# Issuing half of a matrix load from ScalarE's queue instead of SyncE's

## The chip, the cores and the metric

The kernel runs on one core of a Trainium2 chip. The metric is the device time of one execution in microseconds (us). A core has five engines that run their own instruction streams and meet at semaphores: TensorE (PE in the rows, with PEld for its weight loads), VectorE (DVE), ScalarE (ACT), GpSimd (POOL) and SyncE (SP). A transfer between main memory and the on-chip buffers is issued by an instruction in one engine's stream; from there on the core's 16 DMA engines move the data. Reading a number from memory into an engine's register (`TENSOR_LOAD` in the rows) is also an instruction of the stream.

## The reference

For each of 16 batch elements an index picks one of 100 matrices T, and the result is x plus the picked matrix times x, all 512 x 512 in fp32.

```python
Tb = T[fwd_steps - 1]                        # 16 matrices, picked by itok
return x + jnp.einsum('bij,bjk->bik', Tb, x)
```

## The kernel before, in words

The batch elements are worked through one after the other, with two slots for most buffers (`s` is 0 or 1), so that element b+1 is prepared while element b is multiplied. "Stage b" below is the code that an engine runs for one element; there is no scheduler: each engine's order is the order of the program text, and semaphores hold it back.

What is done for one element:

- SyncE reads its index (`picked`, line 132: two dependent `TENSOR_LOAD`s and some register instructions), and issues one transfer of x (1 MB), four transfers of T (256 KB each, one for each group of 32 partitions, `load_T`, line 141; each is cut into pieces of 512 bytes), and later one store of the result (1 MB). `reload(b, s)` waits until the slot's last readers are done: for x until VectorE has taken its rest of the old x, for T until VectorE has transposed the old T.
- VectorE transposes T in four quarters r = 0 to 3 (line 294) and adds the identity to each (line 307), so that the product contains x itself. It takes the rounding rests: `Tt_lo` of a quarter of T (line 320) and `x_lo` of a half of x (line 313). Its order is: transpose 0, identity 0, transpose 1, `Tt_lo` 0, identity 1, `x_lo` of half 0, transpose 2, `Tt_lo` 1, identity 2, `x_lo` of half 1, transpose 3, `Tt_lo` 2, identity 3, `Tt_lo` 3.
- ScalarE rounds x to `x_hi` (two halves, line 244) and each transposed quarter of T to `Tt_hi` (line 249), and copies the finished sums from the accumulators to `y_sb` (`take`, line 254). In stage b its order is: `x_hi` half 0 of element b+1, `Tt_hi` 1 of b+1, take 0 of b, `x_hi` half 1, `Tt_hi` 2, take 1, `Tt_hi` 3, take 2, `Tt_hi` 0 of element b+2, take 3.
- TensorE makes 48 products for each element: hi times hi, hi times lo and lo times hi.

A `Tt_lo` needs the `Tt_hi` of the same quarter, an `x_lo` the `x_hi` of the same half, a `Tt_hi` the quarter with its identity added. So VectorE and ScalarE wait for each other several times in a stage. VectorE waits for all four transfers of an element's T (`T_loaded`, line 326) ahead of transpose 0.

The start is written out: ScalarE issues the first half of x 0, SyncE everything else. The first 128 rows of T 0 come by a transfer of their own and are transposed on TensorE.

Of the kernel before, what the change touches and what calls it, by code (L numbers as in the profile page):

```python
# [35 lines left out]
G = P // BLK  # L36


def cond_resid_kernel(nc: bass.Bass, x: bass.AP, itok: bass.AP, T: bass.AP, out: bass.AP):
    B, D, _ = x.shape  # L40
    K = T.shape[0]

    C = D // P
# [3 lines left out]
    HALVES = 2  # L47
    HC = C // HALVES
    SLOTS = 2
    assert B % SLOTS == 0 and B > 2 * SLOTS and D == G * C * BLK and C == G and C % HALVES == 0  # L50


    TURNS = (B - SLOTS) // SLOTS
    RELOAD_TURNS = (B - 4) // SLOTS

# [3 lines left out]
    T_cols = T.rearrange("t (h a) (g n) -> t g a h n", a=BLK, g=G)  # L59
# [3 lines left out]
    def lanes(g):  # L63
        return slice(g * BLK, (g + 1) * BLK)

    def halves(half):
        return slice(half * HC, (half + 1) * HC)

    ctx = ExitStack()
    with ctx:  # L70
        def sb(name, shape, dt):
            return ctx.enter_context(nc.sbuf_tensor(name, shape, dt))

        def sem(name):
            return ctx.enter_context(nc.semaphore(name))

        identity = sb("identity", [P, P], F32)
        x_sb = [sb(f"x_sb{s}", [P, C, D], F32) for s in range(SLOTS)]

        T_sb = [sb(f"T_sb{s}", [P, D // BLK, C * BLK], F32) for s in range(SLOTS)]  # L80

        Tt_sb = sb("Tt_sb", [P, C, C, P], F32)
        x_hi = [sb(f"x_hi{s}", [P, C, D], F32R) for s in range(SLOTS)]
        x_lo = [sb(f"x_lo{s}", [P, C, D], F32R) for s in range(SLOTS)]
# [14 lines left out]
        T_loaded = [sem(f"T_loaded{s}") for s in range(SLOTS)]  # L99
# [18 lines left out]
        def load_x0(engine, half, loaded):  # L118
            engine.dma_start(x_sb[0][:, halves(half)], x_rows[0, :, halves(half)]).then_inc(loaded, 16)

        block = ctx.enter_context(nc.Block())

        @block.gpsimd
        def _(pool):
            nc.gpsimd.memset(identity[:], 0.0).then_inc(zeroed, 1)
            pool.wait_ge(zeroed, 1)
            nc.gpsimd.affine_select(out=identity[:], in_=identity[:], compare_op=ALU.not_equal, fill=1.0,  # L127
                                    base=0, pattern=[[-1, P]], channel_multiplier=1).then_inc(identity_ready, 1)

        @block.sync  # L130
        def _(sp):
            def picked(b):

                t = sp.value_load(itok[bass.ds(b, 1)].rearrange("(a n) -> a n", a=1), min_val=1 - K, max_val=K)  # L134
                return bass.ds((t + (K - 1)) % K, 1)

            def load_x(b, s):
                sp.dma_start(x_sb[s][:], x_rows[bass.ds(b, 1)].rearrange("o p c k -> (o p) c k")
                             ).then_inc(x_loaded[s], 16)

            def load_T(t, s):
                for g in range(G):
                    sp.dma_start(T_sb[s][lanes(g)], T_cols[t, g].rearrange("o a h n -> (o a) h n")  # L143
                                 ).then_inc(T_loaded[s], 16)

            def store(b, s):

                sp.wait_ge(y_ready, (b + 1) * C)
                sp.dma_start(out_rows[bass.ds(b, 1)].rearrange("o m r k -> (o m) r k"), y_sb[s][:]
                             ).then_inc(y_stored[s], 16)  # L150

            def reload(b, s):

                t = picked(b)

                sp.wait_ge(x_lo_ready, (b - 1) * HALVES)
                load_x(b, s)

                sp.wait_ge(transposed, (b - 1) * C - 1)
                load_T(t, s)  # L160


            t = picked(0)
            sp.dma_start(T0_rows[:], T[t, 0:P].rearrange("o m j -> (o m) j")).then_inc(T0_loaded, 16)
            load_x0(sp, 1, x_loaded[0])
            for g in range(G):
                sp.dma_start(T_sb[0][lanes(g), C:], T_cols[t, g, :, C:].rearrange("o a h n -> (o a) h n")  # L167
                             ).then_inc(T_loaded[0], 16)
            load_x(1, 1)
            load_T(picked(1), 1)  # L170
            reload(2, 0)
            with sp.Fori(0, RELOAD_TURNS) as turn:
                for s in range(SLOTS):
                    b = turn * SLOTS + s
                    reload(b + 3, 1 - s)
                    store(b, s)
            reload(B - 1, 1)
            store(B - 4, 0)
            store(B - 3, 1)
            store(B - 2, 0)  # L180

            for r in range(C):
                sp.wait_ge(y_ready, (B - 1) * C + r + 1)
                sp.dma_start(out_rows[B - 1, :, r], y_sb[1][:, r]).then_inc(y_stored[1], 16)

            sp.wait_ge(y_stored[0], MOVED * B // SLOTS)
            sp.wait_ge(y_stored[1], MOVED * (B // SLOTS - 1 + C))
# [52 lines left out]
        @block.scalar  # L240
        def _(act):
            def round_x(s, half):
                cs = halves(half)
                nc.scalar.copy(x_hi[s][:, cs], x_sb[s][:, cs]).then_inc(x_hi_ready, 1)  # L244

            def round_T(b, s, r, from_sb=True):

                act.wait_ge(Tt_ready, b * C + r + 1)  # L248
                nc.scalar.copy(Tt_hi[s][:, r], Tt_sb[:, r] if from_sb else Tt0_ps).then_inc(Tt_hi_ready, 1)  # L249

            def take(b, s, r):

                act.wait_ge(multiplied, b * C + r + 1)
                nc.scalar.copy(y_sb[s][:, r], acc_ps[s][r][:]).then_inc(y_ready, 1)  # L254

            def stage(b, s, loads, stores, ahead):

                act.wait_ge(x_loaded[1 - s], MOVED * loads)  # L260
                if stores is not None:

                    act.wait_ge(y_stored[s], MOVED * stores)
                for r in range(C):
                    if r < HALVES:
                        round_x(1 - s, r)
                    if r < C - 1:
                        round_T(b + 1, 1 - s, r + 1)
                    elif ahead:
                        round_T(b + 2, s, 0)  # L270
                    take(b, s, r)

            load_x0(act, 0, x0_begun)
            act.wait_ge(x0_begun, MOVED)
            round_x(0, 0)
            round_T(0, 0, 0, from_sb=False)
            for r in range(1, C):
                round_T(0, 0, r)
            round_T(1, 1, 0)
            for s in range(SLOTS):  # L280
                stage(s, s, 1 + s, None, True)
            with act.Fori(1, TURNS) as turn:  # L282
                for s in range(SLOTS):
                    stage(turn * SLOTS + s, s, turn + 1 + s, turn, True)
            stage(B - 2, 0, TURNS + 1, TURNS, False)
            act.wait_ge(y_stored[1], MOVED * TURNS)
            for r in range(C):
                take(B - 1, 1, r)

        @block.vector  # L290
        def _(dve):
# [6 lines left out]
            def add_identity(b, r):  # L298


                dve.wait_ge(transposed, b * C + r)
                block = Tt_sb[lanes(r), r]
                partitions, (chunk, _), column = block.ap
                diagonal = bass.AP(tensor=block.tensor, offset=block.offset,
                                   ap=[partitions, [chunk + column[0], C], [C * column[0], BLK]])
                eye = identity[lanes(r), r * BLK:(r + 1) * BLK].unsqueeze(1).to_broadcast([BLK, C, BLK])
                nc.vector.tensor_tensor(diagonal, diagonal, eye, ALU.add).then_inc(Tt_ready, 1)  # L307
# [73 lines left out]
```

## Time and profile before

| what | value |
|---|---|
| runs shown | 205.07, 203.05, 202.55 us; median 203.05 us |
| profiled execution | span 204.8 us; no other time of this execution is given, so the span stands for its own time |
| busy share of the span | PE 93%, DVE 81%, ACT 49% |
| chain that ended last | DVE 44%, issue 22%, ACT 16%, SP's queue 6%, DMA 6%, PE 4% |
| bytes moved | 50.38 MB at a mean of 246 GB/s |

A busy TensorE here is one whose matmuls overlap each other in the pipeline, and its ends are modelled: 93% says that it is rarely without work, not that it sets the pace. What sets the pace is read from the waits and from the chain. In the chain, "issue" is time in which an engine waited for nothing that the profile shows.

### The profile page before, as it was taken

Reading aid. Unit: us, or ns where it says so; the run is one execution under the profiler, and the core shown is the slowest. Engines: PE = TensorE matmul, PEld = TensorE weight load, DVE = VectorE, ACT = ScalarE, POOL = GpSimd, SP = SyncE. Lnnn points to the kernel's source line nnn. Section 1 sums busy time; section 2 is a strip of 40 time slices with the busy share of each in tenths; the row PEclk is TensorE's granted clock in tenths of the full one; section 3 lists DMA queues with packets and bytes.
Section 4 is the critical chain, followed back from the end, with each engine's and each line's share of the span. In section 5 each row is a group of like instructions: output and inputs, shape, how many; then the busy total and the mean of one; then the engine's idle time right before and its main releaser. Section 6 shows DMA issues by size and latency. Waiting matters only on the chain.

```text
span 204.8 us, 2792 instructions
## 1 busy us (share of the span) xinstructions
PE 189.5 (93%) x796; PEld 150.1 (73%) x796; DVE 166.5 (81%) x224; ACT 100.8 (49%) x160; POOL 0.7 (0%) x6
## 2 busy tenths in 40 slices
PE   7559968999899999999999999999999999999993
PEld 6346836878688787878787787878787887878782
DVE  0249398998989898998989898989989898989910
ACT  3202173635637374636547274736456373746361
POOL 1000000000000000000000000000000000000000
PEclk9757979999999999999999999999999999999999
DMA  3999983999989899999989999999999898942346
GB/s 111 248 284 171 279 130 89 276 276 290 295 272 248 298 226 298 269 269 301 295 263 259 303 232 315 246 268 299 286 284 294 276 246 309 234 188 94 111 183 226
DMA packets 44372, 50.38 MB, mean 246 GB/s; under 512 B 1616, under 2 KB 33872, under 8 KB 42448
## 3 DMA queue, kind: packets, MB, share of 16 engines
q1 hardware_dynamic: 44224, 49.81, 90.6%
q10 hardware_dynamic: 144, 0.52, 0.8%
q14 instruction: 3, 0.02, 0.0%
q8 instruction: 1, 0.02, 0.0%
HBM read 33.55 MB, written 16.78 MB: 246 GB/s over the span
## 4 chain that ended last, share of the span: by engine, by line
DVE 44%; issue 22%; ACT 16%; SPq 6%; DMA 6%; PE 4%; ACTq 1%; DVEq 1%
DVE Tt_sb L294 23%; DVE x_lo L313 11%; DVE Tt_sb L307 8%; ACT x_hi L244 7%; DMA T_sb<-in_L_cond_T_dram 6%; ACT Tt_hi L249 5%; PE acc_ps L192 4%; ACT y_sb L254 4%; SPq L134 3%; DVE Tt_lo L320 2%; SPq L167 1%; SPq L143 1%; DVEq L354 0%; ACTq L282 0%; ACTq L248 0%
## 5 line engine op out<-in xcount | busy, mean ns | idle before, releaser
L192 PE MATMUL acc_ps<-x_lo,Tt_hi 128*128 128x512 f32 x256 | 97.8, 403 | 3.8 <-DVE x_lo L313 3.8
L192 PE MATMUL acc_ps<-x_hi,Tt_hi 128*128 128x512 f32 x256 | 96.9, 400 | 2.3 <-ACT x_hi L244 1.9
L249 ACT CAST Tt_hi<-Tt_sb 128x512 fp32r<-128x512 f32 x63 | 39.2, 622 | 92.2 <-DVE Tt_sb L307 92.2
L192 PE MATMUL acc_ps<-x_hi,Tt_lo 128*128 128x512 f32 x256 | 72.6, 396 | 2.8 <-DVE Tt_lo L320 2.8
L294 DVE STREAM_TRANSPOSE Tt_sb<-T_sb 128x512 f32<-128x512 f32 x63 | 68.5, 1088 | 5.1 <-DMA T_sb<-in_L_cond_T_dram 4.8
L192 PEld LDWEIGHTS acc_ps<-x_lo,Tt_hi 128*128 128x128 f32 x256 | 47.7, 191 | 19.8 <-DVE x_lo L313 10.6
L192 PEld LDWEIGHTS acc_ps<-x_hi,Tt_lo 128*128 128x128 f32 x256 | 49.0, 192 | 13.9 <-DVE Tt_lo L320 3.5
L192 PEld LDWEIGHTS acc_ps<-x_hi,Tt_hi 128*128 128x128 f32 x256 | 48.7, 191 | 13.9 <-ACT x_hi L244 2.6
L320 DVE TENSOR_TENSOR Tt_lo<-Tt_sb,Tt_hi 128x512 fp32r<-128x512 f32 x63 | 41.5, 660 | 10.4 <-ACT Tt_hi L249 10.3
L313 DVE TENSOR_TENSOR x_lo<-x_sb,x_hi 128x1024 fp32r<-128x1024 f32 x32 | 39.2, 1225 | 2.3
L254 ACT COPY y_sb<-acc_ps 128x512 f32<-128x512 f32 x64 | 36.8, 581 | 3.8 <-PE acc_ps L192 3.8
L244 ACT CAST x_hi<-x_sb 128x1024 fp32r<-128x1024 f32 x31 | 32.6, 1051 | 2.1 <-DMA x_sb<-in_x_dram 2.1
L307 DVE TENSOR_TENSOR Tt_sb<-Tt_sb,identity 32x128 f32<-32x128 f32 x63 | 24.0, 380 | 2.0
L223 PE MATMUL acc_ps<-identity 128*128 128x128 f32 x24 | 4.9, 381 | 1.5 <-POOL identity L127 1.5
L340 DVE TENSOR_TENSOR T_rows<-T_rows,identity 128x128 f32<-128x128 f32 x1 | 0.3, 293 | 6.6 <-DMA T_rows<-in_L_cond_T_dram 6.6
L223 PEld LDWEIGHTS acc_ps<-identity 128*128 128x128 f32 x24 | 4.5, 286 | 1.5 <-POOL identity L127 1.5
L344 DVE CAST x_hi<-x_sb 128x1024 fp32r<-128x1024 f32 x1 | 0.7, 693 | 3.0 <-DMA x_sb<-in_x_dram 3.0
L233 PE MATMUL acc_ps<-identity,T_rows 128*128 128x128 f32 x4 | 0.7, 310 | 1.8 <-DVE T_rows L340 1.8
L233 PEld LDWEIGHTS acc_ps<-identity,T_rows 128*128 128x128 f32 x4 | 0.6, 210 | 2.0 <-DVE T_rows L340 2.0
L244 ACT ACT_TABLE_LOAD x1 | 1.3, 1283 | 1.2 <-PEq L370 1.2
L249 ACT CAST Tt_hi<-acc_ps 128x512 fp32r<-128x512 f32 x1 | 0.6, 585 | 2.1 <-PE acc_ps L233 2.1
L320 DVE TENSOR_TENSOR Tt_lo<-acc_ps,Tt_hi 128x512 fp32r<-128x512 f32 x1 | 0.7, 683 | 0.0
(6 smaller groups left out, 0.9 us busy)
## 6 DMA issues: line engine op xcount, KB each, us to landing
x_sb<-in_x_dram SPq DMA_DIRECT2D x15, 1024.0 KB, 5.6
T_sb<-in_L_cond_T_dram SPq DMA_DIRECT2D x60, 256.0 KB, 6.7
out_dram<-y_sb SPq DMA_DIRECT2D x15, 1024.0 KB, 6.8
out_dram<-y_sb SPq DMA_DIRECT2D x4, 256.0 KB, 3.7
T_sb<-in_L_cond_T_dram SPq DMA_DIRECT2D x4, 192.0 KB, 5.7
x_sb<-in_x_dram ACTq DMA_DIRECT2D x1, 512.0 KB, 3.8
x_sb<-in_x_dram SPq DMA_DIRECT2D x1, 512.0 KB, 6.7
T_rows<-in_L_cond_T_dram SPq DMA_DIRECT2D x1, 256.0 KB, 2.6
```

The costliest lines, as they stand in the source:

```text
L134: t = sp.value_load(itok[bass.ds(b, 1)].rearrange("(a n) -> a n", a=1), min_val=1 - K, max_val=K)
L143: sp.dma_start(T_sb[s][lanes(g)], T_cols[t, g].rearrange("o a h n -> (o a) h n")).then_inc(T_loaded[s], 16)
L167: sp.dma_start(T_sb[0][lanes(g), C:], T_cols[t, g, :, C:].rearrange("o a h n -> (o a) h n")).then_inc(T_loaded[0], 16)
L192: return nc.tensor.matmul(acc_ps[s][r][:], T_part[s][:, r, c], x_part[s][:, c], start=first, stop=last)
L223: nc.tensor.matmul(acc_ps[1][C - 1][:, 0:P], identity[:], identity[:], start=True, stop=True)
L244: nc.scalar.copy(x_hi[s][:, cs], x_sb[s][:, cs]).then_inc(x_hi_ready, 1)
L249: nc.scalar.copy(Tt_hi[s][:, r], Tt_sb[:, r] if from_sb else Tt0_ps).then_inc(Tt_hi_ready, 1)
L254: nc.scalar.copy(y_sb[s][:, r], acc_ps[s][r][:]).then_inc(y_ready, 1)
L294: nc.vector.transpose(Tt_sb[:, r].rearrange("p c (h a) -> p h c a", a=BLK), T_sb[s][:, r * C:(r + 1) * C].rearrange("p h (n c) -> p h c n" ...
L307: nc.vector.tensor_tensor(diagonal, diagonal, eye, ALU.add).then_inc(Tt_ready, 1)
L313: nc.vector.tensor_tensor(x_lo[s][:, cs], x_sb[s][:, cs], x_hi[s][:, cs].bitcast(F32), ALU.subtract).then_inc(x_lo_ready, 1)
L320: nc.vector.tensor_tensor(Tt_lo[s][:, r], whole, Tt_hi[s][:, r].bitcast(F32), ALU.subtract).then_inc(Tt_lo_ready, 1)
```

## The change

The four transfers of an element's T are shared between two queues: groups 0 and 1 stay with SyncE, groups 2 and 3 are issued by ScalarE. `picked` and `load_T` become common to both engines, and ScalarE reads the index by itself. In the steady part ScalarE does so in `stage`, right behind `Tt_hi` 3 of element b+1 (for element b+3) and ahead of take 2. At the start it reads the indices of elements 0 and 1 ahead of its first `x_hi`, and issues its four transfers for them behind it; the ones of element 2 follow behind the last `Tt_hi` of element 0. The last two stages load nothing.

```diff
+        def picked(engine, b):
+            t = engine.value_load(itok[bass.ds(b, 1)].rearrange("(a n) -> a n", a=1), min_val=1 - K, max_val=K)
+            return bass.ds((t + (K - 1)) % K, 1)
+
+        def load_T(engine, t, s, groups, first=0):
+            for g in groups:
+                engine.dma_start(T_sb[s][lanes(g), first:],
+                                 T_cols[t, g, :, first:].rearrange("o a h n -> (o a) h n")
+                                 ).then_inc(T_loaded[s], 16)
...
                 sp.wait_ge(transposed, (b - 1) * C - 1)
-                load_T(t, s)
+                load_T(sp, t, s, SP_GROUPS)
...
+            def load_rest_of_T(b, s, first=0):
+                load_T(nc.scalar, picked(nc.scalar, b), s, ACT_GROUPS, first)
+
+            def stage(b, s, loads, stores, ahead, reload=True):
...
                     if r < C - 1:
                         round_T(b + 1, 1 - s, r + 1)
+                        if reload and r == C - 2:
+                            load_rest_of_T(b + 3, 1 - s)
                     elif ahead:
                         round_T(b + 2, s, 0)
                     take(b, s, r)
 
             load_x0(act, 0, x0_begun)
+            t0 = picked(nc.scalar, 0)
+            t1 = picked(nc.scalar, 1)
             act.wait_ge(x0_begun, MOVED)
             round_x(0, 0)
+            load_T(nc.scalar, t0, 0, ACT_GROUPS, first=C)
+            load_T(nc.scalar, t1, 1, ACT_GROUPS)
             round_T(0, 0, 0, from_sb=False)
             for r in range(1, C):
                 round_T(0, 0, r)
+            load_rest_of_T(2, 0)
             round_T(1, 1, 0)
...
-            with act.Fori(1, TURNS) as turn:
+            with act.Fori(1, RELOAD_TURNS) as turn:
...
-            stage(B - 2, 0, TURNS + 1, TURNS, False)
+            stage(B - 4, 0, TURNS, RELOAD_TURNS, True)
+            stage(B - 3, 1, TURNS + 1, RELOAD_TURNS, True, reload=False)
+            stage(B - 2, 0, TURNS + 1, TURNS, False, reload=False)
```

ScalarE in the loop, from `Tt_hi` 3 to take 3 (`acc_ps_2` is read by take 2, `acc_ps_3` by take 3), before:

```order
L249 CAST Tt_hi<-Tt_sb 128x512
L253 REGISTER_ALU
L254 COPY y_sb<-acc_ps_2 128x512
L248 ISA
L249 CAST Tt_hi<-Tt_sb 128x512
L253 REGISTER_ALU
L254 COPY y_sb<-acc_ps_3 128x512
```

and the same place now:

```order
L248 CAST Tt_hi<-Tt_sb 128x512
L123 TENSOR_LOAD in_itok_B_98_dram_ptr
L123 ISA
L123 REGISTER_ALU
L123 TENSOR_LOAD in_itok_B_98_dram
L123 ISA x2
L128 ISA
L128 DMA T_sb<-in_L_cond_T_dram 32x16x128
L128 ISA
L128 DMA T_sb<-in_L_cond_T_dram 32x16x128
L252 REGISTER_ALU
L253 COPY y_sb<-acc_ps_2 128x512
```

The two register reads, their register work and two transfers now stand between `Tt_hi` 3 and take 2.

ScalarE at the start, from its first transfer to its first `Tt_hi`, now (before, the table load stood right behind the first transfer, and nothing between the `x_hi` and the `Tt_hi`):

```order
L120 DMA x_sb<-in_x_dram 128x1024
L123 TENSOR_LOAD in_itok_B_98_dram_ptr
L123 TENSOR_LOAD in_itok_B_98_dram
L123 ISA x2
L123 TENSOR_LOAD in_itok_B_98_dram_ptr
L123 REGISTER_ALU
L123 TENSOR_LOAD in_itok_B_98_dram
L123 ISA x2
L243 ACT_TABLE_LOAD
L243 CAST x_hi<-x_sb 128x1024
```

Two index reads moved ahead of the table load and of the first `x_hi`.

## Rows read from the trace of the kernel before

**Rows 1.** Waits, whole span: who waited for whom, us in total, times, longest.

```profile
DVE Tt_lo L320 <- ACT Tt_hi L249: 10.3, 15, 0.7
DVE Tt_sb L294 <- DMA T_sb<-in_L_cond_T_dram: 4.8, 2, 3.1
...
SPq L149 <- ACT y_sb L254: 52.5, 15, 11.0
```

**Rows 2.** Timeline of VectorE, one stage: start, us, line, [idle before it].

```profile
108.49 1.22 DVE L313 TENSOR_TENSOR x_lo<-x_sb,x_hi 128x1024 fp32r<-128x1024 f32 x1
...
114.58 0.39 DVE L307 TENSOR_TENSOR Tt_sb<-Tt_sb,identity 32x128 f32<-32x128 f32 x1
...
119.37 0.39 DVE L307 TENSOR_TENSOR Tt_sb<-Tt_sb,identity 32x128 f32<-32x128 f32 x1
119.89 1.23 DVE L313 TENSOR_TENSOR x_lo<-x_sb,x_hi 128x1024 fp32r<-128x1024 f32 x1
...
127.66 1.08 DVE L294 STREAM_TRANSPOSE Tt_sb<-T_sb 128x512 f32<-128x512 f32 x1
```

**Rows 3.** Timeline of ScalarE, the same stage.

```profile
115.00 0.62 ACT L249 CAST Tt_hi<-Tt_sb 128x512 fp32r<-128x512 f32 x1 [2.14 <-DVE Tt_sb L307]
115.53 0.58 ACT L254 COPY y_sb<-acc_ps 128x512 f32<-128x512 f32 x1
117.79 0.63 ACT L249 CAST Tt_hi<-Tt_sb 128x512 fp32r<-128x512 f32 x1 [1.69 <-DVE Tt_sb L307]
118.32 0.58 ACT L254 COPY y_sb<-acc_ps 128x512 f32<-128x512 f32 x1
118.79 1.06 ACT L244 CAST x_hi<-x_sb 128x1024 fp32r<-128x1024 f32 x1
```

**Rows 4.** Instructions of line 134, one index read on SyncE: count, ns min/median/max.

```profile
L134 SPq FUSED_REGOPS  x2: 37/96/155, 109.0 to 109.6; - x2
L134 SPq TENSOR_LOAD <-in_itok_B_dram_ptr x1: 822/822/822, 108.1 to 108.1; - x1
L134 SPq ALU_OP  x1: 53/53/53, 109.1 to 109.1; - x1
L134 SPq TENSOR_LOAD <-in_itok_B_dram x1: 461/461/461, 109.1 to 109.1; - x1
```

**Rows 5.** The chain that ended last, at the start: start, us, what.

```profile
0.73 1.98 SPq L134
...
7.40 3.33 SPq L134
10.73 0.04 issue
...
11.83 0.09 SPq L143
...
12.54 0.35 SPq L143
```

**Rows 6.** Timelines of SyncE's queue, VectorE and ScalarE: transfers of T, starts of waits.

```profile
114.20 2.35 SPq L143 DMA_DIRECT2D T_sb<-in_L_cond_T_dram  x4
119.05 0.42 SPq L149 DMA_DIRECT2D out_dram<-y_sb  x1
...
11.09 0.69 DVE L344 CAST x_hi<-x_sb 128x1024 fp32r<-128x1024 f32 x1 [3.05 <-DMA x_sb<-in_x_dram]
...
26.45 0.62 ACT L249 CAST Tt_hi<-Tt_sb 128x512 fp32r<-128x512 f32 x1 [5.35 <-DVE Tt_sb L307]
```

**Rows 7.** Instructions of line 143 between 113.9 and 117 us, last line.

```profile
DMA to landing us min/median/max: 6.0/7.1/8.1
```

**Rows 8.** Busy time by stretch: us, PE, PEld, DVE, ACT, POOL, clock, DMA share, GB/s.

```profile
106.00:111.00 5.00, 5.00 (x24) 4.14 (x23) 4.83 (x7) 4.03 (x6) 0.00 (x0) 1.00 1.18 226
```

**Rows 9.** Instructions of lines 134 and 143 on SyncE, whole span: count, ns min/median/max.

```profile
L134 SPq TENSOR_LOAD <-in_itok_B_dram_ptr x16: 822/828/3328, 0.7 to 165.2; - x16
...
L143 SPq DMA_DIRECT2D T_sb<-in_L_cond_T_dram x60: 317/348/2193, 12.0 to 172.7; - x60
```

More of the change, by code:

```diff
@@ L49, in cond_resid_kernel @@
     SLOTS = 2
+    SP_GROUPS, ACT_GROUPS = (0, 1), (2, 3)
     assert B % SLOTS == 0 and B > 2 * SLOTS and D == G * C * BLK and C == G and C % HALVES == 0
@@ L131, in _ @@
         def _(sp):
-            def picked(b):
-                t = sp.value_load(itok[bass.ds(b, 1)].rearrange("(a n) -> a n", a=1), min_val=1 - K, max_val=K)
-                return bass.ds((t + (K - 1)) % K, 1)
             def load_x(b, s):
@@ L139, in load_x @@
                              ).then_inc(x_loaded[s], 16)
[L141 to L144, printed above, removed]
             def store(b, s):
@@ L152, in reload @@
             def reload(b, s):
-                t = picked(b)
+                t = picked(sp, b)
                 sp.wait_ge(x_lo_ready, (b - 1) * HALVES)
@@ L159, in reload @@
                 sp.wait_ge(transposed, (b - 1) * C - 1)
-                load_T(t, s)
-            t = picked(0)
+                load_T(sp, t, s, SP_GROUPS)
+            t = picked(sp, 0)
             sp.dma_start(T0_rows[:], T[t, 0:P].rearrange("o m j -> (o m) j")).then_inc(T0_loaded, 16)
             load_x0(sp, 1, x_loaded[0])
-            for g in range(G):
-                sp.dma_start(T_sb[0][lanes(g), C:], T_cols[t, g, :, C:].rearrange("o a h n -> (o a) h n")
-                             ).then_inc(T_loaded[0], 16)
+            load_T(sp, t, 0, SP_GROUPS, first=C)
             load_x(1, 1)
-            load_T(picked(1), 1)
+            load_T(sp, picked(sp, 1), 1, SP_GROUPS)
             reload(2, 0)
@@ L254, in take @@
                 nc.scalar.copy(y_sb[s][:, r], acc_ps[s][r][:]).then_inc(y_ready, 1)
-            def stage(b, s, loads, stores, ahead):
+            def load_rest_of_T(b, s, first=0):
+                load_T(nc.scalar, picked(nc.scalar, b), s, ACT_GROUPS, first)
+            def stage(b, s, loads, stores, ahead, reload=True):
                 act.wait_ge(x_loaded[1 - s], MOVED * loads)
```

## The prediction

> **What bounds the kernel now.** I read the waits first. VectorE waits for the transfer of T only twice in the whole run, 4.8 us in all, both times at the start [rows 1]. From element 2 on no compute engine waits for a T transfer. SyncE, from which the change takes work, spends 52.5 us waiting for ScalarE's copies [rows 1]: its time is free in the steady part.
>
> Then the timelines of one stage. Two starts of the same `x_lo` lie 119.89 - 108.49 = 11.40 us apart [rows 2]; that is the period, and with 15 of them it makes most of the span. The `x_lo` at 119.89 follows the end of ScalarE's `x_hi` (118.79 + 1.06 = 119.85) by 0.04 us, while VectorE itself was done with the identity before it at 119.76 [rows 2, 3]. So ScalarE releases it, with 0.1 us of play. Followed back on ScalarE, `x_hi` at 118.79 stands behind take 3, `Tt_hi` 0, take 2 and `Tt_hi` 3, which starts at 115.00 when the identity of 114.58 is done [rows 2, 3]. Each stage thus closes a loop: `x_lo` to identity 3 on VectorE (108.49 to 114.97), then `Tt_hi` 3 to `x_hi` on ScalarE (115.00 to 119.85), then the next `x_lo`. In the ScalarE half there is one pause, the 1.69 us ahead of `Tt_hi` 0 at 117.79 [rows 3]. ScalarE is busy only half the time, but this stretch is one where its delay is passed on.
>
> **What the change adds there.** Between `Tt_hi` 3 and take 2 ScalarE's queue now holds an index read and two transfers.
>
> The index read costs on SyncE 0.822 + 0.461 us for the two loads and 0.037 + 0.155 + 0.053 us for register work [rows 4], 1.53 us in sum, and five steps between them of about 0.04 us, the size of an "issue" row of SyncE's queue [rows 5]: 1.73 us. Two transfers of T with their register work run from 11.83 to 12.54 + 0.35 = 12.89 us [rows 5]: 1.06 us. With a small step to take 2 and its register work this is near 2.9 us. I take SyncE's prices for ScalarE, since the instructions are the same. I also take it that the queue begins on them when `Tt_hi` 3 is handed to the engine, at 115.00, not when it ends: before, take 2 follows 0.53 us behind a `Tt_hi` of 0.62 us [rows 3], so the queue does run ahead.
>
> Take 2 then starts at 115.00 + 2.9 = 117.9 instead of 115.53. `Tt_hi` 0 follows a take by about 0.48 us (118.79 - 118.32 [rows 3]), so at 118.4 instead of 117.79: the 1.69 us of pause are eaten and **0.6 us** are left over. Behind it nothing gives them back: take 3 and `x_hi` follow without a pause, and `x_lo` starts 0.6 us later. On VectorE `Tt_lo` 0 is late too (its `Tt_hi` ends at 119.0), but that ends before the `x_hi` does. Behind VectorE's late `x_lo` come transposes 2 and 3 and the two identities, then `Tt_hi` 3 again, so the loop is longer by 0.6 us every time: 12.0 in place of 11.4 us. TensorE waits for `x_lo` and follows.
>
> The added work stands in 13 stages (for elements 3 to 15, b = 0 to 12): 13 x 0.6 = **7.8 us**.
>
> **What it removes.** SyncE issues two transfers less for an element, 1.06 us. Behind them SyncE waits up to 11.0 us for ScalarE's copies [rows 1], so this is worth nothing. Groups 2 and 3 of T are issued at about 117.0 and 117.5 us of the stage shown, not at 115.2 and 116.2. The four issues take 2.35 us from 114.20, so the last begins near 116.2 (less its own 0.35 us), and lands, by the longest time to landing, at about 116.2 + 8.1 = 124.3 us [rows 6, 7]; it is needed at 127.66 [rows 2], or 128.3 with the longer stages: 3.4 us of cover, of which about 1.3 us go. Nothing waits.
>
> A rule bears on this. In the rows the DMA share during T's pieces is 1.18 at 226 GB/s in one queue [rows 8]: the engines are fully used already. The Trainium skill, "DMA: Bandwidth & Descriptors", section "Issuing engines are not separate DMA queues", says that transfers issued by several engines run on the same 16 DMA engines, and that this only saves the issuing time, which it calls usually small. By that rule the gain is the 1.06 us of SyncE at most, and the sum stays; were the two queues additional bandwidth, T would land sooner, and the sum could fall only by the 4.8 us for which VectorE waits at the start.
>
> **The start.** ScalarE now reads two indices ahead of its table load and its first `x_hi`: some 3.0 us (a first load took 1.98 us there [rows 5], the rest as above) and 1.75 us, 4.7 in sum, less what it waited for x there anyway. VectorE's first `x_lo` is later by up to this; behind that `x_lo` VectorE waited 3.05 us for the other half of x, until 11.09 [rows 6], and the next thing that it waits for is T: both waits together cover it. If the second read takes 3.33 us, as SyncE's did at 7.40 [rows 5], up to 2 us more could come through. ScalarE's first T transfers go out later than before, those of element 1 earlier; whether T 1 lands sooner by it, the rows of one queue do not tell. The bounds are 3.1 us of gain (the longest wait for T, [rows 1]) and some 2.5 us of loss. A second place for a loss is ScalarE's read for element 2 with two transfers ahead of `Tt_hi` 0 at 26.45: it fits into the pause of 5.35 us there [rows 6], unless a load takes up to 3.33 us and each transfer up to 2.19 us to issue [rows 9]. I take 0, in the middle.
>
> **Sum.** The profiled execution spans 204.8 us, 0.9% above the median. 204.8 + 7.8 = 212.6 us against it; against the median of the runs, 203.05 + 7.8, about **211 us**.
>
> **The rivals.**
> - *ScalarE's stretch is longer than SyncE's* (0.25). The reads may wait for the running `Tt_hi` to end (0.62 us, [rows 3]), or meet x's transfer and cost more than 0.82 us, as the 3.33 us at 7.40 [rows 5] show is possible. Against it: the median of SyncE's 16 first loads is 0.828 us [rows 9]. With 0.62 us more the loop grows by 1.2 us: 13 x 1.2 = 15.6, 218.7 us; with a read of twice the price about 1.4 us a stage, 221 us.
> - *T comes late* (0.06). Groups 2 and 3 now sit in another queue than the result's store, which before was behind all of T. If the DMA engines give both queues turns, the store of 1 MB issued near 119.7 us no longer waits for them but takes turns with them. The cover that is left is 2 us; if the last group lands 3 us later, VectorE waits 1 us on top of the 0.6 in each of 13 stages: about 224 us. The Trainium skill, in the same page, section "Queues, rings and completion order", states that each DMA engine goes round robin between the queue rows that have work for it. By that rule such turns happen; no row of one queue shows it.
> - *Within 2%* (0.12). The stretch costs 0.3 us or less over the pause (if it takes 2.6 instead of 2.9 us), or it costs 0.6 and the start gives back all of its 4.8 us: 203 to 207 us.
> - *Faster* (0.05). The mechanism is the start: with groups 2 and 3 issued beside groups 0 and 1, T 0 and T 1 land when VectorE is ready, and the 4.8 us [rows 1] go: 198.2 us. It decides only if ScalarE's stretch is hidden, that is at 2.3 us (115.00 to 117.79 less the 0.48 of take 2) or less. The prices of [rows 4, 5] speak against it.
>
> **The numbers.** The forecast has 0.52. Its own range is 208.5 to 214: 0.5 to 0.7 us a stage and the bounds of the start. Slower by over 2% (more than 4.1 us; about what a measurement of this kernel tells from no change) are the forecast and the first two rivals, 0.52 + 0.25 + 0.06 = 0.83. Within 2% is 0.12, faster 0.05. The range from 206 to 221 us leaves out the faster case, most of the within-2% case and late T, 0.2 together, and a little of the first rival.
>
> **What would show it.** The step from one `x_lo` of half 0 to the next should be near 12.0 us in stages 0 to 12 and 11.4 behind them. ScalarE's idle time ahead of `Tt_hi` 0 (1.69 us) should vanish there, its loads should show near 0.82 and 0.46 us, take 2 should follow `Tt_hi` 3 by 2.9 us, and VectorE should wait for `Tt_hi` 0 and `x_hi`. Waits for T should stay at two, both at the start. I am wrong if take 2 comes within 2.3 us of `Tt_hi` 3, if the period stays, or if VectorE waits for T in the loop.

## The result, and the profile after

The changed kernel took 239.97 us (median of four runs, 239.14 to 240.79) against 202.8 us for the kernel before (202.16 to 205.07): a ratio of 1.181, 95% interval 1.175 to 1.187. It is slower, as forecast, but by 37 us and not by 8. Its profiled execution spans 238.2 us, 33.4 us more than the one of before.

The chain that ended last, by engine and by line. Before, ScalarE's instruction queue had 1% of it:

```profile
DVE 31%; ACTq 26%; issue 18%; ACT 16%; DMA 4%; PE 4%; DVEq 0%
ACTq L123 20%; DVE Tt_sb L306 15%; DVE x_lo L325 9%; ACT Tt_hi L248 7%; ACT x_hi L243 6%; ACTq L128 6%; DVE Tt_sb L319 5%; ACT y_sb L253 4%; DMA T_sb<-in_L_cond_T_dram 4%; PE acc_ps L191 4%; DVE Tt_lo L332 2%; ACTq L292 0%; DVEq L330 0%; ACTq L120 0%; ACTq L252 0%
```

Line 123 is the index read: a fifth of the span, some 48 us, is ScalarE reading numbers into registers, while the two transfers behind it (line 128) have 6%. The waits say who pays (who waited for whom, us, times, longest), to be read beside [rows 1]:

```profile
DVE Tt_lo L332 <- ACT Tt_hi L248: 42.5, 30, 2.8
...
DVE x_lo L325 <- ACT x_hi L243: 6.5, 14, 2.3
...
DVE Tt_sb L306 <- DMA T_sb<-in_L_cond_T_dram: 3.6, 1, 3.6
```

VectorE's wait for `Tt_hi` grew from 10.3 to 42.5 us and has twice the count. Its wait for T did not grow: once, at the start.

VectorE's timeline (start, us, line, what, [idle before it]) gives the period. The first and the last `x_lo` are those of half 1 of elements 1 and 14:

```profile
29.81 1.22 DVE L325 TENSOR_TENSOR x_lo<-x_sb,x_hi 128x1024 fp32r<-128x1024 f32 x1
...
109.54 0.69 DVE L332 TENSOR_TENSOR Tt_lo<-Tt_sb,Tt_hi 128x512 fp32r<-128x512 f32 x1 [2.28 <-ACT Tt_hi L248]
...
110.97 1.23 DVE L325 TENSOR_TENSOR x_lo<-x_sb,x_hi 128x1024 fp32r<-128x1024 f32 x1 [0.32 <-ACT x_hi L243]
...
213.50 1.23 DVE L325 TENSOR_TENSOR x_lo<-x_sb,x_hi 128x1024 fp32r<-128x1024 f32 x1
```

The same two points in the kernel before:

```profile
31.75 1.23 DVE L313 TENSOR_TENSOR x_lo<-x_sb,x_hi 128x1024 fp32r<-128x1024 f32 x1
...
180.06 1.23 DVE L313 TENSOR_TENSOR x_lo<-x_sb,x_hi 128x1024 fp32r<-128x1024 f32 x1
```

Thirteen stages took 180.06 - 31.75 = 148.3 us before, 11.41 each, and 213.50 - 29.81 = 183.7 us after, 14.13 each. So the loop lost 35.4 us, and behind the last point both have 24.7 us left (204.8 - 180.06 and 238.2 - 213.50). Up to the first point the changed kernel's profile is 31.75 - 29.81 = 1.9 us shorter, and 35.4 - 1.9 = 33.5 is the difference of the spans.

Those 1.9 us are not a gain of the change. In all runs with a time and a span on record the time is 1.7 to 1.9 us above the span, so the profile of the kernel before, with 204.8 us, belongs to an execution of an estimated 206.6 us, slower than its four timed runs. Two later profiles with the start of the kernel before (experiments 3 and 6) reach the first point at 29.65 and 29.88 us. By the medians the change costs 37.2 us, of which the loop has 35.4; an estimated 1.8 us are lost ahead of it.

ScalarE in one stage (ACTq rows are its instruction queue), to be read beside [rows 3]:

```profile
103.51 0.62 ACT L248 CAST Tt_hi<-Tt_sb 128x512 fp32r<-128x512 f32 x1 [2.13 <-DVE Tt_sb L319]
107.50 0.86 ACTq L128 DMA_DIRECT2D T_sb<-in_L_cond_T_dram  x2
108.40 0.59 ACT L253 COPY y_sb<-acc_ps 128x512 f32<-128x512 f32 x1 [4.27 <-PE acc_ps L191]
108.89 0.62 ACT L248 CAST Tt_hi<-Tt_sb 128x512 fp32r<-128x512 f32 x1
109.41 0.59 ACT L253 COPY y_sb<-acc_ps 128x512 f32<-128x512 f32 x1
109.88 1.06 ACT L243 CAST x_hi<-x_sb 128x1024 fp32r<-128x1024 f32 x1
```

The pause ahead of `Tt_hi` 0 is gone, as the prediction had it, but take 2 comes 4.89 us behind `Tt_hi` 3 and not 2.9. The releaser named in the third row (TensorE's sum) is not what held it: until 108.36 us the queue was reading the index and issuing the two transfers. SyncE in the same stage:

```profile
101.68 0.36 SPq L144 DMA_DIRECT2D x_sb<-in_x_dram  x1
102.75 0.86 SPq L128 DMA_DIRECT2D T_sb<-in_L_cond_T_dram  x2
110.16 0.42 SPq L150 DMA_DIRECT2D out_dram<-y_sb  x1
```

And the index reads of both queues in the loop (instructions of line 123 from 48 to 180 us: count, ns min/median/max, first and last start). `dram_ptr` is the first of the two dependent loads:

```profile
L123 ACTq TENSOR_LOAD <-in_itok_B_dram_ptr x10: 2871/3010/3271, 47.3 to 174.3; - x10
L123 ACTq TENSOR_LOAD <-in_itok_B_dram x10: 464/468/479, 50.4 to 177.7; - x10
L123 SPq TENSOR_LOAD <-in_itok_B_dram_ptr x9: 823/824/833, 54.9 to 167.9; - x9
```

The same load takes 0.82 us on SyncE and 3.0 us on ScalarE, in the same run. ScalarE's starts while SyncE issues its transfers of T (103.52 us in the stage shown), 1.8 us behind the 1 MB transfer of x. SyncE's stands behind the store's issue. These 2.0 to 2.4 us a stage are the part of the result that the prediction missed.

### The profile page after: what moved, and what is told of

It reads as the page before. It is cut to its first block, busy times and chain, and to the rows that moved or that the text cites. A ratio compares the mean times of both kernels' runs of the same rounds, so it can differ in the third digit from the quotient of the medians.

```text
span 238.2 us, 2867 instructions
## 1 busy us (share of the span) xinstructions
PE 199.5 (84%) x796; PEld 147.7 (62%) x796; DVE 167.8 (70%) x224; ACT 100.3 (42%) x160; POOL 0.7 (0%) x6
## 4 chain that ended last, share of the span: by engine, by line
DVE 31%; ACTq 26%; issue 18%; ACT 16%; DMA 4%; PE 4%; DVEq 0%
ACTq L123 20%; DVE Tt_sb L306 15%; DVE x_lo L325 9%; ACT Tt_hi L248 7%; ACT x_hi L243 6%; ACTq L128 6%; DVE Tt_sb L319 5%; ACT y_sb L253 4%; DMA T_sb<-in_L_cond_T_dram 4%; PE acc_ps L191 4%; DVE Tt_lo L332 2%; ACTq L292 0%; DVEq L330 0%; ACTq L120 0%; ACTq L252 0%
## 5 line engine op out<-in xcount | busy, mean ns | idle before, releaser
L191 PE MATMUL acc_ps<-x_lo,Tt_hi 128*128 128x512 f32 x256 | 99.1, 408 | 19.1 <-DVE x_lo L325 18.3
L191 PE MATMUL acc_ps<-x_hi,Tt_hi 128*128 128x512 f32 x256 | 99.3, 408 | 14.3 <-ACT x_hi L243 9.1
L332 DVE TENSOR_TENSOR Tt_lo<-Tt_sb,Tt_hi 128x512 fp32r<-128x512 f32 x63 | 42.3, 672 | 42.3 <-ACT Tt_hi L248 42.3
L191 PEld LDWEIGHTS acc_ps<-x_lo,Tt_hi 128*128 128x128 f32 x256 | 46.7, 191 | 39.6 <-DVE x_lo L325 31.2
L191 PEld LDWEIGHTS acc_ps<-x_hi,Tt_hi 128*128 128x128 f32 x256 | 46.7, 191 | 34.1 <-ACT x_hi L243 19.8
L253 ACT COPY y_sb<-acc_ps 128x512 f32<-128x512 f32 x64 | 37.3, 588 | 61.6 <-PE acc_ps L191 52.1
```

Source lines behind the costliest of these rows:

```text
L191: return nc.tensor.matmul(acc_ps[s][r][:], T_part[s][:, r, c], x_part[s][:, c], start=first, stop=last)
L332: nc.vector.tensor_tensor(Tt_lo[s][:, r], whole, Tt_hi[s][:, r].bitcast(F32), ALU.subtract).then_inc(Tt_lo_ready, 1)
```

## Experiments

The question is why that load is slow: because ScalarE does it, because of the place where it stands, or because the two transfers behind it do something. The diffs are against the changed kernel unless another is named; ratios are to the kernel before.

**1. The read at another place (e1_early_read).**

```diff
-                            load_rest_of_T(b + 3, 1 - s)
+                            load_T(nc.scalar, t, 1 - s, ACT_GROUPS)
...
                     take(b, s, r)
+                    if reload and r == C - 3:
+                        t = picked(nc.scalar, b + 3)
```

> ScalarE reads the index of the element right behind take 1 instead of behind Tt_hi 3; its two transfers stay where they are. Theory X (an index read is held back by the 8 KB pieces of an x transfer in flight): the read now runs ahead of the x transfer, its first load takes 0.82 us, it is done before Tt_hi 3 may start, and the two transfers (1.1 us) fit into the pause of 1.69 us: stage 11.4 us, 200 to 203 us in all. Rival A (a load in ScalarE's stream is slow by itself while the loop runs, about 3 us): Tt_hi 3 starts 1.2 us late in 13 stages, 214 to 219 us. Rival D (the read is held back by the T transfers that SyncE has just issued): as X.

207.46 us, ratio 1.017 (1.002 to 1.032). Nearly all of the loss is gone. The index reads of ScalarE from 48 to 180 us, and ScalarE behind `Tt_hi` 3 in one stage:

```profile
L123 ACTq TENSOR_LOAD <-in_itok_B_dram_ptr x11: 848/1092/1462, 55.4 to 169.3; - x11
```

```profile
104.17 0.62 ACT L248 CAST Tt_hi<-Tt_sb 128x512 fp32r<-128x512 f32 x1 [2.13 <-DVE Tt_sb L320]
104.36 0.87 ACTq L128 DMA_DIRECT2D T_sb<-in_L_cond_T_dram  x2
105.34 0.59 ACT L253 COPY y_sb<-acc_ps 128x512 f32<-128x512 f32 x1 [0.55 <-issue]
106.96 0.62 ACT L248 CAST Tt_hi<-Tt_sb 128x512 fp32r<-128x512 f32 x1 [1.04 <-DVE Tt_sb L320]
```

The same engine does the same load in 1.1 us when neither x nor T is just issued. The two transfers stayed where the change puts them and, in the stage shown, cost 0.65 us of the 1.69 us pause: nothing comes through. The thirteen stages take 148.5 us, as before the change. The time is above the 200 to 203 us expected all the same; what is left of the loss lies at the start, which this kernel shares between the queues as the changed one does (experiment 4).

**2. x behind T (e2_x_behind_T).** SyncE's `load_x` and its wait move behind its two T transfers.

```diff
-                sp.wait_ge(x_lo_ready, (b - 1) * HALVES)
-                load_x(b, s)
                 sp.wait_ge(transposed, (b - 1) * C - 1)
                 load_T(sp, t, s, SP_GROUPS)
+                sp.wait_ge(x_lo_ready, (b - 1) * HALVES)
+                load_x(b, s)
```

> The changed kernel with SyncE's transfer of x issued behind its two T transfers instead of ahead of them, so that T's 512-byte pieces, not x's 8 KB pieces, are under way when ScalarE reads the index. X: the first load takes about 0.8 us, the stage costs 0.6 us over 11.4, 207 to 211 us. D: the T transfers are issued just before as well, the load stays at 2 to 3 us, 230 to 240 us. A: 2.9 us, 240 us.

Two runs, 242.79 and 238.76 us, too few for an interval; even the shorter is near the 239.97 us of the changed kernel. There is no gain, and the 207 to 211 us expected of the theory that x holds the load up missed. The reads show why:

```profile
L123 ACTq TENSOR_LOAD <-in_itok_B_dram_ptr x10: 1357/1551/1989, 47.5 to 176.5; - x10
L123 ACTq TENSOR_LOAD <-in_itok_B_dram x10: 662/2210/2551, 49.1 to 178.2; - x10
```

The first load is shorter by half, neither the 0.8 us of theory X nor the 2 to 3 us of rival D. But x is now issued just ahead of the second load, and that one takes up to 2.55 us. Most of the delay moved from one load to the other.

**3. SyncE reads beside x (e3_sync_reads_beside_x).** The kernel before, with SyncE's read moved behind its x transfer:

```diff
-                t = picked(b)
-
                 sp.wait_ge(x_lo_ready, (b - 1) * HALVES)
                 load_x(b, s)
+                t = picked(b)
```

> The kernel before, with SyncE's index read moved behind its x transfer; ScalarE reads nothing. X: SyncE's first loads now take 2 to 3.3 us in the loop instead of 0.82, T is issued 2 to 3 us later, and since T has 3.4 us of cover the time stays within 2% (201 to 206 us). A and D: the loads stay at 0.82 us.

```profile
L134 SPq TENSOR_LOAD <-in_itok_B_dram_ptr x11: 1042/2056/3178, 54.6 to 168.2; - x11
```

SyncE's load is now slow too: 2.06 us in the median, up to 3.18, against 0.83 [rows 9]. So it is the place and not ScalarE, and x alone is enough: T is issued only behind this read. The time hardly moved (205.31 us, two runs, ratio 1.013, 1.002 to 1.024), since SyncE has time to spare. The thirteen stages take 148.3 us, as before, so the 1.3% would lie at the start, where executions of the same code differ by as much (experiment 4); a cost of this edit is not shown.

**4. The start alone (e4_start_alone).** T 0 and T 1 shared as in the change, all else from SyncE.

```diff
-                load_T(sp, t, s, SP_GROUPS)
+                load_T(sp, t, s, range(G))
...
-                            load_rest_of_T(b + 3, 1 - s)
...
-            load_rest_of_T(2, 0)
```

> Only the T transfers of elements 0 and 1 are shared between the two queues; from element 2 on SyncE issues and reads everything. If the start is where the changed kernel won back some 2.3 us (T of element 1 was there at 22.67 instead of 24.93 us), this gives about 200.5 us. Rival: the earlier T 1 came from something else, 203 us.

206.59 us, ratio 1.015 (1.004 to 1.026): sharing the start costs, where a gain or nothing was expected. The thirteen stages take 148.4 us, so the cost lies ahead of them. VectorE's first transpose of T 0 came at 15.24 us before, with 1.73 us of wait; here

```profile
19.49 1.08 DVE L302 STREAM_TRANSPOSE Tt_sb<-T_sb 128x512 f32<-128x512 f32 x1 [5.19 <-DMA T_sb<-in_L_cond_T_dram]
```

This profile is the latest of its kind; the changed kernel has the same order at the start:

```profile
16.18 1.08 DVE L306 STREAM_TRANSPOSE Tt_sb<-T_sb 128x512 f32<-128x512 f32 x1 [3.60 <-DMA T_sb<-in_L_cond_T_dram]
```

Executions differ here, but the two orders stay apart: with the start of the kernel before, the transpose comes at 15.24, 13.71 (experiment 3) and 14.00 us (experiment 6); with the shared start at 16.18 to 19.49 us in seven profiles (the changed kernel and experiments 1, 2, 4, 5, 7 and 8).

**5. The read alone (e5_read_alone).** SyncE issues all of T from element 2 on; ScalarE still reads the index at the change's place, and uses it for nothing.

```diff
-                load_T(sp, t, s, SP_GROUPS)
+                load_T(sp, t, s, range(G))
...
-                            load_rest_of_T(b + 3, 1 - s)
+                            picked(nc.scalar, b + 3)
...
-            load_rest_of_T(2, 0)
```

> The changed kernel, but from element 2 on SyncE issues all four groups, and ScalarE only reads the index at the place where the change put it, and uses it for nothing. X: the first load stays near 2.9 us, the read at 3.85 us, 1.5 us more than the pause holds: 13 x 1.5 = 20 us, 221 to 225 us; the two transfers are then worth the other 13 to 14 us. Rival: the transfers are what slows the loop, and the read alone fits: 203 to 207 us.

242.31 us, ratio 1.190 (1.182 to 1.199): a read with no transfer behind it slows the loop as much as the whole change (14.18 us a stage). Both times expected were too low, since the load became longer still with four transfers of T issued around it:

```profile
L123 ACTq TENSOR_LOAD <-in_itok_B_dram_ptr x10: 2892/4118/4606, 47.8 to 175.6; - x10
```

4.12 - 3.01 = 1.1 us more load stand against the 1.05 us of two transfers that are gone, which is why the time is so near to the changed kernel's. It also shows that T's transfers hold the load up, and not x alone.

**6. The loop alone, with the read early (e6_loop_alone).** Start as before; in the loop the read stands right behind `x_hi` of half 1.

```diff
+                    if reload and r == HALVES - 1:
+                        t = picked(nc.scalar, b + 3)
...
-                            load_rest_of_T(b + 3, 1 - s)
+                            load_T(nc.scalar, t, 1 - s, ACT_GROUPS)
...
```

> Start as in the kernel before (SyncE issues all of T for elements 0 to 2); in the loop groups 2 and 3 are ScalarE's, and its index read stands behind x_hi of half 1, where T's pieces are in the middle of their way and ScalarE has a pause. X: first loads 0.82 us, stage 11.4 us, VectorE waits nowhere longer than before: 202 to 204 us, no difference from the kernel before. Rival: sharing T between two queues costs something by itself in the loop (as the 1.7% of the early-read kernel might be): 206 to 207 us.

```profile
L123 ACTq TENSOR_LOAD <-in_itok_B_dram_ptr x11: 857/870/1106, 50.1 to 163.6; - x11
```

203.08 us, ratio 0.995 (0.992 to 0.999), and 148.4 us for the thirteen stages. Half of T from ScalarE's queue in every stage, its read included, costs nothing where the read does not meet freshly issued transfers.

**7. x in pieces of 2 KB (e7_x_in_2KB)**, and **8. a quarter of x (e8_quarter_of_x).** Two ways to change what x is:

```diff
-                sp.dma_start(x_sb[s][:], x_rows[bass.ds(b, 1)].rearrange("o p c k -> (o p) c k")
-                             ).then_inc(x_loaded[s], 16)
+                for c in range(C):
+                    sp.dma_start(x_sb[s][:, c], x_rows[bass.ds(b, 1), :, c].rearrange("o p k -> (o p) k")
+                                 ).then_inc(x_loaded[s], 16)
...
```

```diff
+                cs = slice(0, C if isinstance(b, int) and b < 3 else 1)
+                sp.dma_start(x_sb[s][:, cs], x_rows[bass.ds(b, 1), :, cs].rearrange("o p c k -> (o p) c k")
```

> The changed kernel with SyncE's transfer of x cut into four transfers with pieces of 2 KB in place of 8 KB; the bytes are the same. If long pieces hold the index read back: first loads 0.8 to 1.3 us, 208 to 215 us. If it is the transfer of x as such, whatever its pieces: first loads 2.3 to 3.2 us, 232 to 242 us.

> The changed kernel with three quarters of the x transfers of elements 3 to 15 left out (256 KB each are moved). If x is what holds the index read back: first loads 0.8 to 1.6 us, about 208 to 217 us. If it is the T transfers that SyncE has issued just before (D): first loads stay above 2 us, 228 to 240 us.

Four transfers of 2 KB pieces: 237.06 us, ratio 1.164 (1.157 to 1.171), as expected if x holds the load up whatever its pieces:

```profile
L123 ACTq TENSOR_LOAD <-in_itok_B_dram_ptr x10: 1146/2779/3183, 45.6 to 170.1; - x10
```

The size of the pieces is not what makes the load slow. But two of the ten loads took only 1.15 and 1.41 us (at 102.4 and 115.0 us) although x and T were issued around them as in the other stages; why, no run shows. A quarter of x (the kernel leaves out the rest and so does not compute the reference's result): 222.82 us, ratio 1.094 (1.088 to 1.101), between the two times expected:

```profile
L123 ACTq TENSOR_LOAD <-in_itok_B_dram_ptr x11: 1401/1612/2018, 46.8 to 174.7; - x11
```

3.01 - 1.61 = 1.4 us less in 13 stages are 18.2 us; from 239.97 us that gives 221.8, near the 222.82 measured. So the time follows the load nearly one to one. x is the larger part of the delay, but with a quarter of it the load still takes twice 0.82 us; T's transfers, issued beside it, have a part as well (experiment 5).

**9. The shared start in another order (e9_x1_behind_T1).** The early read of experiment 6, the start shared as in the change, but SyncE's x 1 behind its T 1:

```diff
-            load_x(1, 1)
             load_T(sp, picked(sp, 1), 1, SP_GROUPS)
+            load_x(1, 1)
```

> The start is shared as in the change; in the loop ScalarE's index read stands right behind x_hi half 1, where the run of the loop alone (203.08 us) showed a first load of 0.86 to 0.9 us and no cost. What is left is the start, which cost 1 to 1.5% when it was shared alone (206.59 us, T 0 transposed from 19.49). New: SyncE issues x 1 behind its two transfers of T 1, not ahead of ScalarE's transfers of T 0. Theory: the start lost because ScalarE's groups of T 0 (issued near 6.5 to 7.5 us) stood in the DMA engines behind the 1 MB of x 1 issued at 5.45. Then T 0's transposes start near 15 to 16 us, and the time is 200 to 203.5 us. Rival: the start is held by ScalarE's two index reads and its late x_hi, or by T 0 itself sharing its bytes with T 1; then T 0's transposes stay near 18.5 to 19.5 and the time is 205 to 207.5 us.

```profile
13.31 1.08 DVE L307 STREAM_TRANSPOSE Tt_sb<-T_sb 128x512 f32<-128x512 f32 x1 [1.40 <-DMA T_sb<-in_L_cond_T_dram]
```

201.58 us, ratio 0.990 (0.987 to 0.993). T 0 is transposed from 13.31 us, not from 16.18 to 19.49. What cost at the start was not the sharing but that x 1 stood ahead of half of T 0. That ScalarE's reads hold the start is refuted: they are still there.

**10. x 0 from ScalarE (e10_x0_by_scalar).** Experiment 6 with both halves of x 0 issued by ScalarE at once, instead of the second by SyncE behind its first index read:

```diff
-            load_x0(sp, 1, x_loaded[0])
...
             load_x0(act, 0, x0_begun)
+            load_x0(act, 1, x_loaded[0])
```

> The loop-alone version (203.08 us, 0.995 of before) with one change: ScalarE issues both halves of x 0 at its start, where SyncE before issued the second half behind its first index read. Candidate for a kernel faster than both. Theory: the second half lands earlier by the time of SyncE's first read (some 3 us), VectorE no longer waits 3.05 us for it, and the start is earlier by what T 0 leaves of that: 200 to 202.5 us. Rival: T 0 sets the start, VectorE waits for T 0 instead (its wait of some 1.7 to 3.1 us grows by what it no longer waits for x), and the time stays at 202.5 to 204 us.

201.28 us, ratio 0.990 (0.986 to 0.994). VectorE's wait of 3.05 us for that half [rows 6] is gone, and T 0 is transposed from 11.77 us.

**11. Both (e11_both_starts)**, and **12. the same start with every T from SyncE (e12_before_new_start).** Number 11 is number 10 with x 1 behind T 1; number 12 makes the two edits of the start in the kernel before:

```diff
-            load_x0(sp, 1, x_loaded[0])
...
-            load_x(1, 1)
             load_T(picked(1), 1)
+            load_x(1, 1)
...
             load_x0(act, 0, x0_begun)
+            load_x0(act, 1, x_loaded[0])
```

> The version in which ScalarE issues both halves of x 0 (201.28 us, ratio 0.990) with one more edit: SyncE issues x 1 behind its four transfers of T 1. Theory: T 1, for which VectorE waited 1.1 us until 19.42, lands some 2 to 3 us sooner, since the 1 MB of x 1 no longer stands ahead of it, and x 1 is needed only near 21 us: 199 to 201 us. Rival: x 1 is then late for ScalarE's x_hi of element 1, and the time stays at 201 to 203 us.

> The same start as in the version above (both halves of x 0 from ScalarE, x 1 behind T 1), but every transfer of T from SyncE's queue as before the change. It tells whether the shared loop is worth anything once the start is mended. Theory (the loop's period is set by VectorE and ScalarE, and issuing half of T elsewhere only frees SyncE): the same as the version above within 0.5%. Rival (the shared loop gained the 0.5% that was measured for it alone): 0.4 to 1 us slower than the version above.

199.06 us, ratio 0.982 (0.979 to 0.985), and 199.19 us, ratio 0.983 (0.980 to 0.987). Both are faster than the kernel before, by 1.7 to 1.8%. VectorE at the first transpose of T 1 in number 12, which came at 24.93 us before (22.89 and 23.09 us in experiments 3 and 6):

```profile
17.40 1.09 DVE L294 STREAM_TRANSPOSE Tt_sb<-T_sb 128x512 f32<-128x512 f32 x1
```

No wait stands ahead of it. The two differ only in whether half of T is issued by ScalarE in the loop, and in the time they do not differ: the 0.5% of experiment 6 do not return here, and the shared queue is worth nothing that these runs can measure. The profiles agree: in the kernel before and in experiments 1, 3, 4, 6 and 9 to 12 the thirteen stages take 148.3 to 148.5 us. Among these kernels only the start differs.

## Why the prediction was right in its direction and wrong in its size

- **The loop and its pause: right.** ScalarE's stretch from `Tt_hi` 3 to `x_hi` is on the path, 1.69 us of pause are eaten, the rest is passed on. Experiment 8 shows it nearly one to one; experiments 1 and 6 show that the two transfers alone disappear in the pause.
- **The first load: this term failed.** The sum took 0.822 us, from SyncE's row [rows 4]; it measured 2.87 to 3.27 us. All else in the stretch came out: second load 0.47 us, two transfers 0.86 us from the first issue to the end of the last (1.05 with their register work), the queue running ahead of the cast. 2.9 + (2.87 - 0.82) = 4.95 us, against the 4.89 seen.
- **The sum with the right term.** With the median load the stretch is 2.9 + 3.01 - 0.82 = 5.09 us, the rest over the 2.3 us that are free is 2.8, and 13 stages give 36 us, where the loop lost 35.4. In the loop the chain of reasoning carried; one duration was taken from the wrong place.
- **The first rival had the mechanism and stopped short.** It named x's transfer and the row of 3.33 us at 7.40 us [rows 5], and then took a read at twice its price. At 3.33 us, 2.9 + 2.5 - 2.3 = 3.1 us a stage would have given 203 + 40 = 243 us. The median of [rows 9] spoke against it only in appearance: SyncE reads its index a good while after x and T were issued, so most of the 16 loads stand at one kind of place, and were taken as evidence for another. The 3.33 us load stood behind x 1 and T 0, which is the kind of place that the change creates.
- **What the change removes: worth nothing, right.** Two queues in place of one changed 199.19 us to 199.06 (experiments 12 and 11). That agrees with the rule weighed in the prediction, of the Trainium skill, "DMA: Bandwidth & Descriptors", section "Issuing engines are not separate DMA queues". The prediction's reading that the engines were fully used at a share of 1.18 and 226 GB/s [rows 8] does not hold for the bytes: a stretch of experiment 1, shown below, moved 410 GB/s at a share of 1.05.
- **T's cover: right.** VectorE waits for T once, at the start, and the rival of a late T was not seen. Whether the engines take turns between the two queues no run separated.
- **The start: taken as 0, between a gain of 3.1 and a loss of 2.5.** It cost an estimated 1.8 us by the medians, and 1.5% of the time alone (experiment 4). The first lies within the bounds and the second, some 3 us, a little above them, but for another reason than the prediction gave: the cost comes from x 1 standing ahead of half of T 0, which experiment 9 shows. The prediction had counted ScalarE's reads there and not this order.

## What to carry to other kernels

The same load took from 0.82 to 4.6 us in these runs, so an instruction that reads memory has no fixed price: take its duration from rows at a place with the same transfers issued just ahead of it, and where a place is new, carry the longest row into the sum, not the median. A register read in a compute engine's stream belongs where nothing large has just been issued, and well ahead of the transfer that needs it; in this loop the two transfers themselves cost nothing where there was a pause. In the loop it did not matter which queue issues half of T. At the start the order did: issuing the second half of x 0 ahead of the index read, and x 1 behind T 1, was worth 1.7 to 1.8% of the time.

## What the runs showed of the hardware

Neither the busy share of the DMA engines nor the bytes moved tells how long the load takes. Each row is a first load's own stretch: from:to, us, busy of PE, PEld, DVE, ACT and POOL, clock, DMA share, GB/s. The kernel before, 0.82 us:

```profile
108.14:108.96 0.82, 0.82 (x5) 0.69 (x4) 0.68 (x2) 0.82 (x3) 0.00 (x0) 1.00 1.21 207
```

The changed kernel, 2.87 us:

```profile
103.52:106.39 2.87, 2.87 (x14) 2.40 (x13) 2.19 (x4) 0.62 (x1) 0.00 (x0) 1.00 0.90 360
```

The read at another place (experiment 1), 0.92 us:

```profile
135.13:136.05 0.92, 0.92 (x5) 0.56 (x3) 0.92 (x1) 0.92 (x2) 0.00 (x0) 1.00 1.05 410
```

And a quarter of x (experiment 8), 1.64 us:

```profile
136.19:137.83 1.64, 1.64 (x9) 1.37 (x8) 1.00 (x2) 0.61 (x1) 0.00 (x0) 1.00 0.84 259
```

The highest share, 1.21, goes with the shortest load; 410 GB/s go with 0.92 us and 259 GB/s with 1.64. The Trainium skill, "DMA: Bandwidth & Descriptors", section "Latency and other measured facts", gives 0.2 us as the mean access time of the main memory and 2 us at high load. By these two figures, slower access by 1.8 us would turn 0.82 into an estimated 2.6 us, near the 2.9 seen. But the load is not slow in the stretch of 410 GB/s, in which the trace holds pieces of a store alone. So high load in general is not the measure here, and the runs decide.

What the slow loads have in common is that transfers which read main memory were issued at most some 2 us earlier, or during the load. The two short loads of experiment 7 show that this alone does not always make a load slow. Reads that have been under way for longer do not: the 0.82 us of the kernel before were measured while pieces of T, issued 3 us earlier, still moved. A store of 1 MB just issued does not do it either. In the changed kernel it goes out at 110.16 us, and SyncE's read stands 0.9 us behind (instructions of line 123, 100 to 112 us):

```profile
L123 SPq TENSOR_LOAD <-in_itok_B_dram_ptr x1: 823/823/823, 111.1 to 111.1; - x1
```

Whether the load stands in line in the memory, on the way to it, or behind the making of the transfers' descriptors was not separated by these runs and stays open.

Two smaller things. ScalarE's queue issues its transfers while the engine is still casting: in experiment 1 the first begins 0.19 us behind the start of a `Tt_hi` of 0.62 us. And an issue can be slow in itself: in experiment 4 the two transfers of T 1 took 4.01 us of ScalarE's queue at the start. The same pair took 2.35 us in the changed kernel and 0.86 us in experiment 9, where x 1 had not been issued ahead of it; the pair in the loop takes 0.86:

```profile
7.80 4.01 ACTq L128 DMA_DIRECT2D T_sb<-in_L_cond_T_dram  x2
```
